# Mamba block with a gated feed-forward on one core: new engine orders, rounding on ACT, eps and shift on DVE, 42 unread PE products

**Profiler page.** The page is one execution under the profiler, slowest core; times in us unless marked ns, Lnnn a source line. Parts: engine busy times, 40 slices in busy tenths (PEclk is TensorE's granted clock), DMA queues, the critical chain, the costliest instruction groups (busy, mean ns, idle before and its releaser), DMA issues.

```text
span 314.2 us, 3937 instructions
## 1 busy us (share of the span) xinstructions
PE 250.5 (80%) x935; PEld 139.1 (44%) x935; DVE 204.8 (65%) x413; ACT 203.0 (65%) x317; POOL 184.3 (59%) x226
## 2 busy tenths in 40 slices
PE   2559448615668879959499999799999899999995
PEld 2323212201333667624145554345565345555993
DVE  2861787794795867958278999784259694433432
ACT  1657957567962769863688988668558767361331
POOL 2677887894797766469617755693514594332210
PEclk9999796957655979989969999999999999999998
DMA  7907579999699955799925667960004870002300
GB/s 244 386 18 195 174 229 233 240 241 293 155 219 249 252 150 135 208 230 228 242 82 134 155 165 204 269 215 35 0 1 142 233 246 20 0 1 72 98 2 17
DMA packets 17959, 50.37 MB, mean 160 GB/s; under 512 B 2152, under 2 KB 3320, under 8 KB 17552
## 3 DMA queue, kind: packets, MB, share of 16 engines
q1 hardware_dynamic: 17936, 50.11, 58.7%
HBM read 46.90 MB, written 3.21 MB: 159 GB/s over the span
## 4 chain that ended last, share of the span: by engine, by line
PE 40%; DMA 20%; issue 12%; ACT 11%; POOL 8%; DVE 5%; SPq 1%; DVEq 0%; POOLq 0%; ACTq 0%
DMA pair<-delta_rows 18%; PE p_dve L837 11%; PE p_out L847 10%; ACT L334 5%; POOL hc L673 4%; PE p_act L828 4%; PE p_act L830 3%; PE p_act L829 3%; DVE h L586 2%; ACT silu_up L456 2%; PE p_act L768 2%; PE p_y L796 2%; POOL zu L657 1%; DMA hid<-in_mod 1%; ACT pair L429 1%
## 5 line engine op out<-in xcount | busy, mean ns | idle before, releaser
L673 POOL TENSOR_TENSOR hc<-h,cb 128x512 f32<-128x512 f32 (+1 forms) x80 | 85.2, 1074 | 31.4 <-DVE h L586 28.1
L628 DVE TENSOR_TENSOR hid<-silu_up,p_dve 128x512 f32<-128x512 f32 (+1 forms) x80 | 45.9, 576 | 62.2 <-PE p_dve L837 38.0
L429 ACT ACTIVATE pair<-pair,neg_a 128x512 f32<-128x512 f32 (+1 forms) x80 | 49.5, 633 | 46.2 <-DMA pair<-delta_rows 46.0
L837 PE MATMUL p_dve<-h2w,w 128*128 128x512 f32 (+1 forms) x160 | 71.6, 537 | 7.7 <-POOL h2w L715 7.7
L586 DVE TENSOR_TENSOR_SCAN h<-pair,h,p_dve 128x512 f32<-128x512 f32 (+1 forms) x64 | 73.2, 1144 | 1.7 <-DVE p_dve L571 0.7
L847 PE MATMUL p_out<-hid,wo 128*128 128x512 f32 (+1 forms) x160 | 70.9, 526 | 0.3
L334 ACT ACT_TABLE_LOAD x53 | 68.0, 1283 | 1.6 <-PEq L893 0.7
L715 POOL TENSOR_TENSOR h2w<-h,wrow 128x512 f32<-128x512 f32 (+1 forms) x40 | 42.3, 1061 | 38.0 <-PE p_dve L837 20.2
L456 ACT ACTIVATE silu_up<-p_act 128x512 f32<-128x512 f32 (+1 forms) x80 | 39.7, 510 | 37.4 <-PE p_act L830 30.8
L571 DVE TENSOR_TENSOR p_dve<-pair,p_b 128x512 f32<-128x512 f32 (+1 forms) x80 | 46.3, 579 | 17.6 <-DMA pair<-delta_rows 11.3
L828 PE MATMUL p_act<-h_hi,w_hi 128*128 128x512 f32 (+1 forms) x80 | 48.2, 602 | 9.1 <-ACT silu_up L456 8.8
(11 more groups left out here) (98 smaller groups left out, 234.0 us busy)
## 6 DMA issues: line engine op xcount, KB each, us to landing
pair<-delta_rows SPq DMA_DIRECT2D x48, 512.0 KB, 6.2
pair<-delta_rows SPq DMA_DIRECT2D x32, 256.0 KB, 3.9
wrow<-gate_rows SPq DMA_DIRECT2D x12, 512.0 KB, 7.0
wrow<-gate_rows SPq DMA_DIRECT2D x8, 256.0 KB, 3.8
h<-in_w SPq DMA_DIRECT2D x1, 1024.0 KB, 6.1
w<-in_w SPq DMA_DIRECT2D x1, 1024.0 KB, 9.8
wo<-in_wo SPq DMA_DIRECT2D x1, 1024.0 KB, 11.7
x<-in_x SPq DMA_DIRECT2D x1, 896.0 KB, 7.8
```

The costliest lines, as they stand in the source:

```text
L429: nc.scalar.activation(slot, slot, ACT.Exp, scale=neg_a[:, g:g + 1]).then_inc(s["decayed"], 1)
L628: dve.tensor_tensor(hid[:, n % NU, 0:w], silu_up[:, n % NSU, 0:w], bank_[:, 0:w], ALU.mult).then_inc(s["multiplied"], 1)
L673: pool.tensor_tensor(hc[:, n % NHC, 0:w], h[:, k, 0:w], cb[:, c % 2, 0:w], ALU.mult).then_inc(s["hc_ready"], 1)
L837: pe.matmul(bank_[:, 0:w], w1[:, k * P:(k + 1) * P], h2w[:, e % NHW, 0:w], start=True, stop=True).then_inc(s["dve_full"], 1)
```

**Old kernel.**

| what | us |
|---|---|
| median of 3 runs | 314.31 |
| the profiled execution | 316.08 |
| its span | 314.2 |
| PE busy | 250.5 (80%) |
| DVE busy | 204.8 (65%) |
| ACT busy | 203.0 (65%) |
| POOL busy | 184.3 (59%) |

**Task.**

```python
# first half: selective state-space layer, 16 states for each channel
h  = layernorm(x) * (1 + ca) + sa
xc = silu(causal_conv4(h) + conv_b)
delta = softplus(xc @ Wd.T + bd); B = xc @ Wb.T; C = xc @ Wc.T
state[t] = exp(A * delta[t]) * state[t-1] + delta[t] * xc[t] * B[t]
y[t] = sum over 16 states of state[t] * C[t]
x  = x + ga * ((y * sigmoid(h @ Wg.T + bg)) @ Wo.T + bo)
# second half: 8 experts, hidden width 256, each token weighs its best 2
h  = layernorm(x) * (1 + cb) + sb
w  = softmax of the two largest of h @ gate_kernel, zero for the others
x  = x + gb * sum over experts of w_e * ((silu(h @ w0_e) * (h @ w1_e)) @ wo_e)
```

**Modification.** All six orders are new. After the exp of every chunk but the first, 1 + exp is rounded by two ACT passes (+1, then -1) where POOL did both in one instruction; POOL keeps the addition and the subtraction around it. Of the layer norm's small steps DVE now adds eps, POOL keeps the power, and DVE forms the shift in one instruction. PE's order has 42 pieces `fill`: products of the identity with 256 columns of `const`, written to the PSUM bank that the next piece for ACT will overwrite, and read by nobody. A `fill` waits, as that next piece does, until ACT has emptied the bank. The orders are cut to PE's start and ACT's.

```diff
--- before.py
+++ after.py
@@ ORDER @@
...
     "pe": """
-        norm1:0 proj:0 gate:0 z:0 b:0 c:0 norm1:1 conv:1 gate:1 z:1 c:1 norm1:2 conv:2 sum:0 norm1:3 sum:0 b:1 sum:0
-        z:2 conv:3 sum:0 c:2 attn:0 gate:2 norm1:4 sum:1 norm2:0 z:3 logits:0 sum:1 up:0*2 wT:0 up:0*4 sum:1 b:2
-        lin:0*2 down:0 lin:0 sum:1 down:0 lin:0 up:0 c:3 attn:1 down:0 lin:0 down:0 lin:0 up:0 gate:3 lin:0 down:0*2
-        lin:0 up:0 down:0 lin:0 up:0 lin:0 down:0 norm2:1 down:0 lin:0 up:0 sum:2 logits:1 down:0 lin:0 down:0 lin:0
...
+        norm1:0 fill:0*2 proj:0 gate:0 fill:0*2 z:0 c:0 fill:0*5 norm1:1 fill:0 conv:1 b:0 z:1 fill:0*22 norm1:2
+        gate:1 conv:2 sum:0 c:1 z:2 sum:0*2 b:1 fill:0*2 sum:0 gate:2 attn:0 norm1:3 fill:0 norm2:0 logits:0 wT:0 c:2
+        conv:3 up:0*5 lin:0*6 down:0*5 up:0*5 lin:0*3 sum:1 up:0 lin:0*2 up:0 down:0*2 sum:1 down:0 up:0*4 down:0*2
+        lin:0*2 b:2 down:0 lin:0*2 sum:1 z:3 down:0*2 norm1:4 down:0 sum:1 gate:3 attn:1 lin:0 c:3 conv:4 norm2:1
+        down:0*2 fill:0 logits:1 sum:2 z:4 fill:0*6 wT:1 up:1*4 sum:2 yT:0 up:1*2 sum:2 lin:1*5 down:1 up:1*2 down:1*2
+        b:3 down:1 lin:1*2 up:1*2 sum:2 down:1*2 attn:2 up:1*2 lin:1*4 down:1*2 norm2:2 lin:1 down:1 logits:2 up:1*2
+        down:1*3 sum:3 lin:1*2 wT:2 up:1 lin:1 up:1 lin:1 up:2 down:1 up:2 down:1*3 up:2*2 lin:2*4 sum:3 up:2*2 yT:1
+        down:2 up:2*2 lin:2 down:2*2 sum:3 gate:4 lin:2 up:2 down:2 up:2 b:4 lin:2*2 sum:3 c:4 up:2 attn:3 up:2*2
...
     "act": """
-        tok1:0 norm1:0 weights:0*4 gate:0 xc:0 z:0 c:0 exp:0 ln:0 tok1:1 norm1:1 tok1:2 conv:1 gate:1 decay:0 z:1
-        decay:0 exp:1 decay:0 ln:1 decay:0 c:1 decay:0 norm1:2 decay:0 tok1:3 decay:0*6 norm1:3 tok1:4 decay:0*4
-        conv:2 decay:1*2 z:2 decay:1 exp:2 decay:1 ln:2 decay:1*2 c:2 decay:1 conv:3 decay:1 tok2:0 decay:1 norm1:4
-        decay:1*2 gate:2 norm2:0 decay:1 z:3 top:0 decay:1 exp:3 decay:1 ln:3 decay:1 up:0*2 wT:0 up:0*2 decay:1
-        decay:2*5 up:0*3 decay:2 c:3 decay:2*2 up:0 gate:3 tok2:1 up:0*2 norm2:1 up:0 decay:2*3 top:1 up:0 conv:4
-        up:0*2 wT:1 up:0 decay:2*2 up:0 up:1*2 yT:0 up:1 decay:2 z:4 decay:2 exp:4 decay:2 ln:4 decay:3 up:1 decay:3*2
-        up:1*2 decay:3 up:1 decay:3*2 up:1 decay:3 up:1 gate:4 tok2:2 up:1*2 decay:3 norm2:2 decay:3*2 up:1*3 top:2
-        decay:3*2 up:1*2 wT:2 up:2 decay:3*2 up:2 yT:1 up:2*2 decay:3 c:4 decay:3 decay:4*2 up:2 decay:4*3 up:2*2
-        decay:4 up:2*2 tok2:3 norm2:3 up:2*3 top:3 up:2*3 wT:3 decay:4 up:2 up:3*2 decay:4*3 yT:2 up:3*2 decay:4*5
-        up:3*2 decay:4 up:3*5 tok2:4 up:3 norm2:4 up:3*2 top:4 up:3*2 wT:4 up:4 yT:3 up:4*15 yT:4""",
+        tok1:0 norm1:0 weights:0 gate:0 xc:0 z:0 exp:0 ln:0 tok1:1 c:0 norm1:1 weights:0*3 conv:1 decay:0*2 z:1
+        decay:0*3 exp:1 ln:1 decay:0*3 tok1:2 decay:0*2 norm1:2 decay:0*3 gate:1 conv:2 decay:0*2 z:2 c:1 decay:0
+        decay:1 tok1:3 exp:2 decay:1*3 gate:2 tok2:0 norm2:0 decay:1 top:0 decay:1 norm1:3 ln:2 wT:0 decay:1*4 c:2
+        tok1:4 conv:3 up:0*5 decay:1*2 up:0*5 decay:1*3 up:0*4 decay:1 decay:2 up:0*2 decay:2*2 z:3 exp:3 norm1:4
+        decay:2 ln:3 decay:2*3 c:3 gate:3 tok2:1 conv:4 norm2:1 decay:2*3 top:1 decay:2*2 z:4 wT:1 up:1 yT:0 up:1*3
+        exp:4 decay:2*3 up:1*2 decay:2 ln:4 decay:3*2 up:1*4 decay:3*4 up:1 tok2:2 norm2:2 up:1*3 top:2 decay:3*5 wT:2
+        up:1*2 up:2*4 decay:3*2 yT:1 decay:3 up:2*4 decay:3*2 decay:4 gate:4 decay:4*2 up:2*2 c:4 up:2*2 decay:4*4
+        tok2:3 up:2 norm2:3 up:2*2 decay:4 top:3 decay:4*4 wT:3 up:2 decay:4*4 up:3*2 yT:2 up:3*6 tok2:4 up:3*2
+        norm2:4 top:4 up:3*2 wT:4 up:3*4 up:4*6 yT:3 up:4*10 yT:4""",
...
@@ -245,7 +234,7 @@
             dve_set act_set pe_set pool_set w_hi w_lo mod_ready fold_ready proj_ready proj_taken diag_ready
             act_full act_free dve_full b_full
             aggr1 stat1 veps1 rstd1_ready shift1 xn1_ready biased tap conv_done xc_ready
-            za_ready ze_ready zu_ready t_ready soft_ready zl_ready delta_ready dx_ready
+            za_ready ze_ready one_up zu_ready t_ready soft_ready zl_ready delta_ready dx_ready
             delta_out dx_out
             decayed mixed scanned hc_ready summed yg_ready
             x2_ready aggr2 stat2 veps2 rstd2_ready shift2 xn2_ready h2_hi_ready h2_lo_ready
@@ -405,6 +394,11 @@
                     if c > 0:
                         act.wait_ge(s["delta_ready"], c)
                     nc.scalar.activation(ze[:, 0:w], za[:, 0:w], ACT.Exp, scale=-1.0).then_inc(s["ze_ready"], 1)
+                    if c > 0:
+                        act.wait_ge(s["ze_ready"], c + 1)
+                        nc.scalar.activation(zu[:, 0:w], ze[:, 0:w], ACT.Identity, bias=1.0).then_inc(s["one_up"], 1)
+                        act.wait_ge(s["one_up"], c)
+                        nc.scalar.activation(zu[:, 0:w], zu[:, 0:w], ACT.Identity, bias=-1.0).then_inc(s["zu_ready"], 1)
                     if c == 0:
                         act.wait_ge(s["small_in"], 16)
                         nc.scalar.activation(neg_a[:], small[:, C_LOGA:C_LOGA + NG], ACT.Exp).then_inc(s["act_set"], 1)
@@ -491,6 +485,9 @@
                 dve.wait_ge(s["aggr" + q], TILES[c + 1])
                 for j in tiles:
                     dve.bn_aggr(mv[:, j, :], stats[:, int(q) - 1, j, :]).then_inc(s["stat" + q], 1)
+                own = slice(TILES[c], TILES[c + 1])
+                dve.wait_ge(s["stat" + q], TILES[c + 1])
+                dve.tensor_scalar(veps[:, int(q) - 1, own], mv[:, own, 1], EPS, None, ALU.add).then_inc(s["veps" + q], 1)
 
             setup(dve.memset(zeros[:], 0.0))
             setup(dve.memset(hT[:, 0:PAD], 0.0))
@@ -503,6 +500,13 @@
                 if kind == "stat1":
                     dve.wait_ge(s["x_in" if c else "x0_in"], 16)
                     statistics("1", c, mv1)
+                if kind in ("shift1", "shift2"):
+                    q = kind[5]
+                    mv, rstd, shift = (mv1, rstd1, shift1) if q == "1" else (mv2, rstd2, shift2)
+                    own = slice(TILES[c], TILES[c + 1])
+                    dve.wait_ge(s[f"rstd{q}_ready"], c + 1)
+                    dve.scalar_tensor_tensor(shift[:, own], mv[:, own, 0], -1.0, rstd[:, own], ALU.mult,
+                                             ALU.mult).then_inc(s["shift" + q], 1)
                 if kind == "rep":
                     for rep, col in ((wb_rep, C_WB), (wc_rep, C_WC)):
                         src = small[:, col:col + NS].rearrange("p (n i) -> p n i", i=1).to_broadcast([P, NS, GC])
@@ -640,21 +644,15 @@
                 J = w // P
                 if kind in ("stat1", "stat2"):
                     q = kind[4]
-                    mv, rstd, shift = (mv1, rstd1, shift1) if q == "1" else (mv2, rstd2, shift2)
+                    rstd = rstd1 if q == "1" else rstd2
                     own = slice(TILES[c], TILES[c + 1])
-                    ve = veps[:, int(q) - 1, own]
-                    pool.wait_ge(s["stat" + q], TILES[c + 1])
-                    pool.tensor_scalar(ve, mv[:, own, 1], EPS, None, ALU.add).then_inc(s["veps" + q], 1)
-                    pool.tensor_scalar(shift[:, own], mv[:, own, 0], -1.0, None, ALU.mult).then_inc(s["veps" + q], 1)
                     pool.wait_ge(s["pool_set"], 1)
-                    pool.wait_ge(s["veps" + q], 2 * (c + 1))
-                    pool.tensor_tensor(rstd[:, own], ve, mhalf[:, 0:J], ALU.pow).then_inc(s[f"rstd{q}_ready"], 1)
-                    pool.wait_ge(s[f"rstd{q}_ready"], c + 1)
-                    pool.tensor_tensor(shift[:, own], shift[:, own], rstd[:, own], ALU.mult).then_inc(s["shift" + q], 1)
+                    pool.wait_ge(s["veps" + q], c + 1)
+                    pool.tensor_tensor(rstd[:, own], veps[:, int(q) - 1, own], mhalf[:, 0:J],
+                                       ALU.pow).then_inc(s[f"rstd{q}_ready"], 1)
                 if kind == "sft":
                     pool.wait_ge(s["ze_ready"], c + 1)
                     pool.wait_ge(s["act_free"], evicted(("z", c, 0)))
-                    pool.tensor_scalar(zu[:, 0:w], ze[:, 0:w], 1.0, 1.0, ALU.add, ALU.subtract).then_inc(s["zu_ready"], 1)
                     pool.tensor_tensor(zr[:, 0:w], zr[:, 0:w], ze[:, 0:w], ALU.add).then_inc(s["t_ready"], 1)
                     pool.wait_ge(s["zu_ready"], c + 1)
                     pool.wait_ge(s["t_ready"], c + 1)
@@ -742,11 +740,19 @@
             pe.wait_ge(s["const_in"], 16)
             pe.wait_ge(s["dense_in"], 16)
 
+            next_turn = 0
             for kind, c, k in pieces("pe"):
                 n = c * NG + k
                 w = SZ[c]
                 tiles = range(w // P)
                 piece = (kind, c, k)
+                next_turn = act_turn.get(piece, next_turn - 1) + 1
+                if kind == "fill":
+
+                    if next_turn >= PA:
+                        pe.wait_ge(s["act_free"], evicted(act_order[next_turn - PA]))
```

(66 more changed lines are left out.)

**Outcome.** Change in run time: -9.2%.

The kernel after took 286.49 us, the median of 4 runs (283.58 to 289.16), against 314.48 us for the kernel before in its 4 runs: a ratio of 0.9085, 95% interval 0.8992 to 0.9178. Ratios and their intervals rest on the fast executions, those within 1.5% of a kernel's fastest, while medians take in all; the traces of these two kernels are of slow ones, 289.16 us after and 316.08 us before.

A forecast was written before the change was run, and what follows sets the result against it. The prediction took PE as the late bound, with DMA also limiting 60 to 120 us. Gains of 5 us (clock), 3 us (table loads) and 2 us (rounding), less 1 us for fillers delaying real work, gave 305 us, range 296 to 315.

The forecast's parts named there:

- PE bounds the late part, so the end moves only if the feed-forward work starts or runs earlier, and what only empties ACT there is worth nothing: Late in the kernel: PE, busy 29.44 of 30 us between 210 and 240 us, is the bound; emptying ACT gains nothing.
- Higher clock before 130 us by the fillers and the reordered work, 5 us: Between 60 and 120 us: fewer long PE holes keep the clock up; 10.6 us at full clock, half counted, 5 us.
- Twelve table loads fewer, 3 us: On ACT: 41 table loads against 53 of 1.28 us take 15 us off, about 3 us of it on the chain.
- Rounding on ACT, eps and shift on DVE, 2 us and even: POOL's 1.91 us rounding becomes two 0.54 us ACT passes, worth 2 us on the chain; eps and shift about even.
- Fillers ahead of the third chunk hold it up, 319 us: Before the third chunk's first transpose: 22 fillers delay its convolution and scans, about 319 us; slower by over 1%: 0.14.

**Why the prediction was right in direction and wrong in size.**

The main cause is the six new orders: with them alone, no fillers and every step on its old engine, the kernel took 293.73 us beside 312.86 us for the kernel before on the same chip (a ratio of 0.9307, where the kernel after has 0.9085). They act most where the second chunk's feed-forward work begins. From its first hidden block on, the kernel before took 173.3 us and the kernel after 155.1 us; old orders behind a new first part took 173.2 us, new orders behind an old first part 154.5 us.

The forecast was 305 us (296 to 315), 9 us of gain; 28 us came. Its steps:

- *PE bounds the late part, so the end moves only if the feed-forward work starts or runs earlier, and what only empties ACT there is worth nothing.* This step failed. It read 29.44 busy us of 30 between 210 and 240 us as a bound on all that is late. But from the second chunk's first hidden block on (141 us) PE stood 13.3 us, 7.0 of them in that chunk's 16 blocks, and its clock in these was 0.94. The new orders won 18.2 us in that stretch and 8.6 us ahead of it. What the step put at nothing was worth 7.6 us by the ratio: so much the kernel before gained when only ACT's table loads and waits at the fourth chunk's decay pieces were taken out (and with them that chunk's decay), with its orders as they were.
- *Higher clock before 130 us by the fillers and the reordered work, 5 us.* The clock rose, but not by the fillers: between 60 and 90 us it was 0.89 without any filler, 0.85 with them and 0.67 in the kernel before. It rose together with the first chunk's hidden blocks, which now run there, from 73 us on where they had begun at 99 us. Without fillers the kernel took 286.86 us, with them 286.49 us; the ratios, 0.922 and 0.9085 on two chips, leave up to some 4 us for them open. What the clock is worth by itself no run shows.
- *Twelve table loads fewer, 3 us.* The size was near: 12 loads cut into the new ACT order cost 5.2 us, and 12 taken out of the old one gave 3.7 us (312.86 to 309.14). On the cost of one, the Trainium skill (ScalarE: Activation LUTs, What ACT_TABLE_LOAD costs) has 1283 ns for the load, which the trace shows, and 1380 ns of drain on top for every switch, which it does not: a decay that started at 154.34 and took 0.72 us was followed by a load at 155.07 and the silu at 156.37.
- *What was left out.* ACT's waits for transfers, where finished products stand behind them: from the second chunk's first block on 22.2 us in the kernel before, 1.5 us after. Freeing the fourth chunk's decay pieces from waits alone gave 3.5 us (312.86 to 309.35), from waits and loads 6.5 us (to 306.4), with the same old orders.
- *Rounding on ACT, eps and shift on DVE, 2 us and even.* Neither shown nor refuted: the kernel with the orders alone took 293.73 us and that with these steps too, without fillers, 286.86 us, but on two chips; by the ratios to the kernel before it is 0.9%, about 3 us, with intervals that overlap. The 0.54 us that the forecast took for an ACT pass is a mean over two widths; a pass over 512 columns took 0.63 us.
- *Fillers ahead of the third chunk hold it up, 319 us.* The strongest rival did not come about, though the 42 fillers took 22.1 us of PE, not 18; no loss from them shows.

Of the 18.2 us, 7.7 us went when the loads and waits of ACT at the fourth chunk's decay pieces did: without them the stretch took 165.6 us by the same old orders. Without those at the fifth's too it took 164.4 us, a step too small for one trace to carry. About 3 us more can be counted as work that the new orders have done before the stretch begins: 58 instead of 61 `up` blocks of 0.69 us and 72 instead of 80 state-sum instructions are left in it. The rest, about 7 us, goes for the most part with PE's standing elsewhere: with ACT relieved at the fourth chunk it still stood 9.8 us of the 165.6, where the kernel after has 3.9. The trace names 3.5 us of that as PE's wait for POOL's weighted tokens in front of `lin`, which the kernel after does not have. What it is worth stays open, since no run took it away alone.

**What to carry to other kernels.**

A busy share near 1 in one window does not make an engine the bound of everything behind it: cut the run at a piece that both orders share, and sum its idle time from there to the end. On an engine that serves two chains in order, a piece that waits for a transfer must not stand in front of a piece that frees a buffer of the busiest engine; put it behind, in blocks that also share a table set. Before products are added to hold the clock, look whether the reordering has already filled the holes.

**What the runs showed of the hardware.**

After PE's wait of 4.40 us at 157 us in the kernel before, a 512-column product took 0.63 us in the record where it takes 0.39 us a little earlier, and the two halves of a `down` product together 1.91 us, not 1.02 us. The granted clock was 0.50 between 157 and 162 us and 1.00 between 148 and 152 us: the lower of the two levels (1.2 GHz) after the wait, the higher (2.4 GHz) before it. So a wait on ACT cost PE more than its own length.

DVE's subtraction that forms delta took 1.14, 0.68 and 1.53 us for the three chunks of 512 columns in the kernel before and 0.67 to 0.69 us in the kernel after, with the same operands; for the two chunks of 256 columns it took 1.25 and 1.28 us, and 0.42 us after. In the four long ones POOL had begun to add or multiply two tiles of SBUF 0.1 to 0.3 us earlier. In the short one of the kernel before, at 66.45 us, DVE began just ahead of POOL, and POOL's two products took 3.00 us where two took 2.49 us at 61.97 us. In the kernel after POOL computes the small power or waits for delta. One kernel shows both lengths: with the new orders first and the old ones behind, 512 columns of delta took 0.69 us at 102.2 us, and 256 columns 1.40 us at 143.8 us, across two of POOL's products. That agrees with the Trainium skill (GPSIMD Engine Reference, Key points): POOL shares its SBUF interfaces with DVE and contends with DVE instructions that have two SBUF inputs.
